# Residual sums held in PSUM for the last two chains of a four-layer conditioned transformer

### Which function is being tuned?

```python
def _ln(x):
    m = jnp.mean(x, axis=-1, keepdims=True)
    v = jnp.mean(jnp.square(x - m), axis=-1, keepdims=True)
    return (x - m) * jax.lax.rsqrt(v + EPS)      # EPS 1e-5 in layers 1 and 2, 1e-6 in layer 3
cond = jax.nn.silu(c) @ wc.T + bc
sh1, sc1, g1, sh2, sc2, g2 = jnp.split(cond, 6, axis=-1)
h = _ln(x) * (1.0 + sc1) + sh1
x = x + g1 * _gqa_attn(h, wq, wk, wv, wo)        # layer 3: x + g1 * (gelu(h @ w1 + b1) @ w2 + b2)
h = _ln(x) * (1.0 + sc2) + sh2
x = x + g2 * _mlp(h, w1, b1, w2, b2)
```

### What was edited?

For chains 7 and 8 a matmul of the identity with x opens each PSUM group, and the branch's product is added to it in the bank. Statistics and xn read the bank; a third group of the statistics, prepared once, adds epsilon to the variance. After xn, `settle` writes x with the next bias added (or picks the own tile) and frees the bank. VectorE in place of ScalarE turns the transposed xn into hT. The last sum is copied from PSUM to x. GpSimd makes the two prepared groups and no longer adds biases for these chains. Two hunks that declare the buffers and the semaphore are left out.

```diff
 LAST_KV_CHAIN = 7
+
+RESIDENT = (7, 8)
+
+
 JOBS = [(l, t) for l in (0, 1) for t in range(TT)] + [(2, OWN)]
 JOB_CHAIN = [2, 2, 3, 4, 5, 5, 6, 7, 8]
...
     def put(point, *stage):
         plan.setdefault(point, []).append(stage)
-        if stage[0] == "norm" and stage[2] and stage[2:] in BIAS_ROWS:
+        if stage[0] == "norm" and stage[2] and stage[2:] in BIAS_ROWS and stage[1] not in RESIDENT:
             plan[point].append(("bias", *stage[1:]))
         if HEAT.get(stage, 0):
             plan[point].append(("heat", *stage))
...
             n = SPARE[use]
             if n >= SPARES:
                 pe.wait_ge(spare_free[n % SPARES], n // SPARES)
+
+        def held_by(m, l, w):
+
+            if w:
+                return "ssm_out" if l == 3 else "out", m, l
+            return "down", m if (m, l) != (len(CHAINS) - 1, 2) else LAST_KV_CHAIN, l - 1
         def masked(v):
             j, g, kt = TICKS[v]
...
                 for i in range(2):
                     pool.memset(vx[i][:, :, HD:HD + 1], 1.0).then_inc(consts_ready, 1)
+            def epsilons():
+
+                for i in range(2):
+                    pool.memset(bn_eps[i][:, :], 0.0).then_inc(pool_step, 1)
+                pool.wait_ge(pool_step, 5)
+                for i in range(2):
+                    pool.memset(bn_eps[i][:, 8:9], 128 * EPS[2 + i]).then_inc(eps_ready, 1)
+
             def gated(l):
                 pool.wait_ge(gates_ready, l // 2 + 1)
...
                     m = s[1]
                     n = CHAINS[m][1]
                     pool.wait_ge(var_ready, STATS[s[1:]] + 1)
-                    pool.tensor_tensor(rstd[m % 2][:, 0:n], ve[m % 2][:, 0:n], minus_half[:, 0:n], ALU.pow).then_inc(rstd_ready, 1)
+                    found = mv[m % 2][:, 0, 1:2] if m in RESIDENT else ve[m % 2][:, 0:n]
+                    pool.tensor_tensor(rstd[m % 2][:, 0:n], found, minus_half[:, 0:n], ALU.pow).then_inc(rstd_ready, 1)
                 elif s[0] == "angles":
                     constants()
+                elif s == ("v", 0, 0):
+                    epsilons()
                 elif s[0] == "rope":
                     i = s[1]
...
                 elif s[0] == "hT":
                     m, l, w = s[1:]
                     n = 128 * CHAINS[m][1]
+                    if m in RESIDENT:
+                        return
                     wait_full(act, *s)
                     act.wait_ge(mod_ready, 1 if (l, w) == (0, 0) else 2)
                     nc.scalar.activation(hT[m][:, 0:n], bank(*s)[:, 0:n], ACT.Identity, bias=mod_shift[:, l, w:w + 1],
...
                 else:
                     nc.vector.tensor_scalar(ve[i][:, 0:n], mv[i][:, 0:n, 1], EPS[l], None, ALU.add).then_inc(var_ready, 1)
+            def pick_own(t, here):
+
+                if t == 0:
+                    return nc.vector.tensor_scalar(x[:, OWN, :], here, sel[:, t:t + 1], None, ALU.mult)
+                return nc.vector.scalar_tensor_tensor(x[:, OWN, :], here, sel[:, t:t + 1], x[:, OWN, :], ALU.mult, ALU.add)
+
+            def resident_statistics(use, w):
+
+                _, m, l = use
+                i, e = m % 2, int(l + w == 3)
+                wait_full(dve, *use)
+                dve.wait_ge(eps_ready, 2)
+                link(nc.vector.bn_stats(bn_eps[e][:, 0:6], bank(*use)[:, 0:D]))
+                nc.vector.bn_aggr(mv[i][:, 0, :], bn_eps[e][:, :]).then_inc(var_ready, 1)
+
+            def settle(m, l, w):
+
+                t = CHAINS[m][0]
+                use = held_by(m, l, w)
+                here = bank(*use)[:, 0:D]
+                if (l, w) == (2, 0):
+                    dve.wait_ge(ld_sel, 16)
+                    last = pick_own(t, here)
+                else:
+                    dve.wait_ge(gated_ready, l + 1)
+                    last = nc.vector.tensor_tensor(x[:, t, :], here, bias_g[(l, w)][:, :], ALU.add)
+                last.then_inc(free(*use), 1)
+
             def update(use, w):
                 _, m, l = use
                 t0, n = CHAINS[m]
+                if m in RESIDENT and l + w < LAYERS:
+                    resident_statistics(use, w)
+                    return
                 if (l, w) in BIAS_ROWS:
-                    for k in before_attention(m) if w == 0 and l < ATT_LAYERS else (m,):
+                    for k in () if m in RESIDENT else before_attention(m) if w == 0 and l < ATT_LAYERS else (m,):
                         dve.wait_ge(xb_ready, BIASED[(k, l, w)] + 1)
                 wait_full(dve, *use)
+                if m in RESIDENT:
+                    nc.vector.tensor_copy(x[:, OWN, :], bank(*use)[:, 0:D]).then_inc(free(*use), 1)
+                    return
                 here = x[:, t0:t0 + n, :]
                 nc.vector.tensor_tensor(here, bank(*use)[:, 0:128 * n].rearrange("p (t f) -> p t f", f=D),
                                         here, ALU.add).then_inc(free(*use), 1)
...
                 if (l, w) == (1, 1):
                     dve.wait_ge(ld_sel, 16)
                     for t in range(t0, t0 + n):
-                        if t == 0:
-                            link(nc.vector.tensor_scalar(x[:, OWN, :], x[:, t, :], sel[:, t:t + 1], None, ALU.mult))
-                        else:
-                            link(nc.vector.scalar_tensor_tensor(x[:, OWN, :], x[:, t, :], sel[:, t:t + 1], x[:, OWN, :],
-                                                                ALU.mult, ALU.add))
+                        link(pick_own(t, x[:, t, :]))
             def stage(s):
                 if s[0] == "max":
...
                     before = [k for k in list(NORMS)[:NORMS[s[1:]]] if k[0] % 2 == i]
                     if before:
                         wait_full(dve, "hT", *before[-1])
-                    for t in range(n):
+                    if m in RESIDENT:
+                        nc.vector.tensor_scalar(xn[i][:, 0, :], bank(*held_by(m, l, w))[:, 0:D], mv[i][:, 0, 0:1], rstd[i][:, 0:1],
+                                                ALU.subtract, ALU.mult).then_inc(xn_ready, 1)
+                        settle(m, l, w)
+                    for t in range(0 if m in RESIDENT else n):
                         if l == 0:
                             last = nc.vector.tensor_scalar(xn[i][:, t, :], x[:, t0 + t, :], rstd[i][:, t:t + 1], None, ALU.mult)
                         else:
                             last = nc.vector.tensor_scalar(xn[i][:, t, :], x[:, t0 + t, :], mv[i][:, t, 0:1], rstd[i][:, t:t + 1],
                                                            ALU.subtract, ALU.mult)
                         last.then_inc(xn_ready, 1)
-                elif s[0] == "hT" and s[2:] == (2, 0):
-
-                    m = s[1]
+                elif s[0] == "hT" and (s[1] in RESIDENT or s[2:] == (2, 0)):
+
+                    m, l, w = s[1:]
                     t0, n = CHAINS[m]
+                    if m in RESIDENT:
+                        wait_full(dve, *s)
+                        nc.vector.tensor_scalar(hT[m][:, 0:128], bank(*s)[:, 0:128], mod_scale[:, l, w:w + 1], mod_shift[:, l, w:w + 1],
+                                                ALU.mult, ALU.add).then_inc(free(*s), 1)
+                        if (l, w) != (2, 0):
+                            return
                     wait_taken(dve, *s)
                     if t0 == 0:
                         dve.wait_ge(ld_sel, 16)
...
                             known.add((m, l, side, i))
                             wait_taken(pe, "rep", m, l, side, i)
+            def residual(s, w):
+
+                m, l = s[1:]
+                wait_free(pe, *s)
+                if m in RESIDENT:
+                    if held_by(m, l, w) in SPARE and held_by(m, l, w)[1] in RESIDENT:
+                        wait_taken(pe, *held_by(m, l, w))
+                    else:
+                        for k in before_attention(m):
+                            pe.wait_ge(xb_ready, BIASED[(k, l, w)] + 1)
+                    mm(bank(*s)[:, 0:D], ident[:, :], x[:, CHAINS[m][0], :], start=True, stop=False)
+
             def tokens(s, turned_in, weight):
-                wait_free(pe, *s)
                 n = CHAINS[s[1]][1]
                 for t in range(n):
-                    last = mm(bank(*s)[:, D * t:D * t + D], turned_in[:, 128 * t:128 * t + 128], weight, start=True, stop=True)
+                    last = mm(bank(*s)[:, D * t:D * t + D], turned_in[:, 128 * t:128 * t + 128], weight,
+                              start=s[0] == "v" or s[1] not in RESIDENT, stop=True)
                 last.then_inc(full(*s), 1)
             def stage(s):
...
                     last.then_inc(full(*s), 1)
                 elif s[0] == "out":
                     m, l = s[1:]
+                    residual(s, 0)
                     wait_taken(pe, "oT", m)
                     pe.wait_ge(gated_ready, l + 1)
                     tokens(s, oT[m % 2], wout[l][:, :])
...
                     m, l = s[1:]
                     wait_taken(pe, "hT", m, l, 0)
```

(9 more changed lines are left out.)

### Where does the old version spend its time?

One profiled execution on the slowest core, in us unless ns is written; L12 is line 12 of the kernel. 1 busy time (PEld: TensorE's weight loads), 2 busy tenths in 40 slices (PEclk: granted clock), 3 DMA queues, 4 the chain that ended last, 5 costly groups with the idle time before them and its releaser, 6 DMA issues.

```text
span 230.7 us, 6181 instructions; the slowest of 8 cores (228.9 to 230.7 us)
## 1 busy us (share of the span) xinstructions
PE 199.1 (86%) x2419; PEld 134.2 (58%) x2419; DVE 145.0 (63%) x394; ACT 142.1 (62%) x290; POOL 47.6 (21%) x97
## 2 busy tenths in 40 slices
PE   0689998999998997996998898999978889997773
PEld 0589544656665664774776665667537664434552
DVE  4788769989979764556578846790625549601231
ACT  7373765987777577563344666679874552777241
POOL 6563000454401020001041120240422100000121
PEclk9999999999999999998589999999999999979999
DMA  3999231000000000000000000000000000000000
GB/s 79 182 364 287 82 80 18 4 5 1 6 1 4 0 6 3 0 3 0 4 0 4 0 4 6 0 4 4 3 0 0 0 3 0 4 0 3 0 1 11
DMA packets 7246, 6.77 MB, mean 29 GB/s; under 512 B 1757, under 2 KB 6194, under 8 KB 7218
## 3 DMA queue, kind: packets, MB, share of 16 engines
q1 hardware_dynamic: 7218, 6.38, 10.1%
HBM read 5.67 MB, written 0.07 MB: 25 GB/s over the span
## 4 chain that ended last, share of the span: by engine, by line
PE 62%; DVE 14%; ACT 10%; issue 5%; DMA 4%; SPq 2%; POOL 2%; DVEq 0%; ACTq 0%
PE o_acc L1214 12%; PE smax L1149 7%; DVE nmax L944 7%; PE st L1194 7%; PE spare L1334 6%; DMA wada<-in_wada 4%; PE spare L1345 3%; PE spare L1381 3%; PE st L1254 3%; ACT probs L721 3%; PE spare L1131 3%; PE smax L1232 2%; PE spare L1261 2%; PE st L1189 2%; PE smax L1154 2%
## 5 line engine op out<-in xcount | busy, mean ns | idle before, releaser
L944 DVE TENSOR_REDUCE nmax<-smax 128x1 f32<-128x512 f32 (+3 forms) x144 | 77.6, 593 | 14.7 <-PE smax L1154 9.4
L721 ACT ACTIVATE probs<-st 128x512 f32<-128x512 f32 x120 | 65.4, 594 | 14.3 <-PE st L1194 10.3
L1149 PE MATMUL smax<-kx,qx 64*128 64x512 bf16 (+3 forms) x144 | 37.8, 355 | 3.5 <-DVE nmax L944 2.5
L1214 PE MATMUL o_acc<-probs,vx 128*9 128x128 f32 x960 | 39.3, 279 | 0.5 <-POOL probs L697 0.4
L1194 PE MATMUL st<-qx,kx 64*128 64x128 bf16 x416 | 32.9, 221 | 1.4 <-ACT probs L721 0.7
L668 POOL TENSOR_TENSOR rstd<-ve,minus_half 128x1 f32<-128x1 f32 (+1 forms) x17 | 10.5, 617 | 91.7 <-DVE ve L912 76.8
L1214 PEld LDWEIGHTS o_acc<-probs,vx 128*9 128x9 f32 x960 | 19.7, 90 | 11.0 <-issue 2.9
L1194 PEld LDWEIGHTS st<-qx,kx 64*128 64x128 bf16 x416 | 21.2, 96 | 8.4 <-ACT probs L721 5.2
L1149 PEld LDWEIGHTS smax<-kx,qx 64*128 64x128 bf16 x144 | 11.3, 94 | 20.2 <-DVE nmax L944 8.7
L1254 PE MATMUL st<-lay_k,ident 128*128 128x256 bf16 x129 | 19.4, 273 | 0.3 <-ACT probs L721 0.3
L775 ACT ACTIVATE kx<-spare,edge 128x512 bf16<-128x512 f32 (+1 forms) x19 | 12.5, 664 | 11.1 <-PE spare L1334 11.0
(11 more groups left out here) (142 smaller groups left out, 293.7 us busy)
## 6 DMA issues: line engine op xcount, KB each, us to landing
wada<-in_wada SPq DMA_DIRECT2D x3, 384.0 KB, 10.1
row<-in_row_vecs SPq DMA_DIRECT2D x1, 896.0 KB, 8.7
wqkv<-in_wqkv SPq DMA_DIRECT2D x3, 192.0 KB, 9.1
qx<-parts SPq DMA_DIRECT2D x12, 48.0 KB
wup<-in_wup SPq DMA_DIRECT2D x2, 256.0 KB, 6.7
wdown<-in_wdown SPq DMA_DIRECT2D x2, 256.0 KB, 7.5
wup<-in_wup SPq DMA_DIRECT2D x1, 341.0 KB
x<-in_x SPq DMA_DIRECT2D x2, 128.0 KB, 2.3
```

The lines of the kernel that those rows point to most:

```text
L721: nc.scalar.activation(probs[:, v % PROB_SLOTS, :], st[v % ST_BANKS][:, :], ACT.Exp, scale=SCALE).then_inc(exp_done, 1)
L944: nc.vector.tensor_reduce(nmax[:, n % NMAX_SLOTS, c:c + 1], smax[i % MAX_BANKS][:, 0:max_keys(j)], AX.X, ALU.max, negate=True).then_inc(sm ...
L1149: last = mm(smax[i % MAX_BANKS][:, 0:n], qx[l % 2][rows_, h % PLACES, q_slice(j)], kx[l % 2][rows_, k_place(l, h), 0:n], start=True, stop= ...
L1214: last = mm(o_acc[VW * r:VW * r + HD + 1, 128 * g:128 * g + 128], vx[l % 2][:, H * kt + R * g + r, :], probs[:, v % PROB_SLOTS, 128 * r:12 ...
```

### How long did it take before?

| | before |
|---|---|
| time, median of 3 | 233.24 us (232.79 to 233.49) |
| span of the profiled execution, slowest core | 230.7 us |
| spans of the 8 cores | 228.9 to 230.7 us |
| TensorE matmul busy | 199.1 us (86%) |
| VectorE busy | 145.0 us (63%) |
| ScalarE busy | 142.1 us (62%) |
| GpSimd busy | 47.6 us (21%) |
| chain that ended last, by engine | PE 62%, DVE 14%, ACT 10%, issue 5%, DMA 4% |
| granted TensorE clock, cores | 0.960 to 0.985 |

### What happened to the run time?

Change in run time: +1.4%.

The changed kernel takes 236.50 us (median of 4, 235.66 to 237.76) against 233.37 us for the kernel before (median of 4, 232.79 to 233.69). The ratio is 1.0139, 95% interval 1.0105 to 1.0172, or 2.5 to 4.0 us more. The change makes the kernel slower.

The account below looks back on a forecast made before the run. Latency of short serial chains was taken to bound both stretches. Chain 7's loss of about +4.0 us and the tail's gain of about -1.3 us gave net +2.7 us: 235.9 us, range 234.2 to 237.4.

Parts of the forecast that it names:

- The second up bank of chain 6 must wait for the held sum, +1.3 us.: Chain 7's stretch: bank, freed by the add at 173.50 before, must wait to about 175.7; chain 7's hT transpose stands behind.
- hT queues behind chain 6's update on VectorE, some +0.8.: Chain 7: its hT moves behind chain 6's whole update on VectorE, claimed to add some +0.8 us more.
- Chain 5's replication waits for the second held bank, then picks and hT queue, +1.7.: Before chain 7's transpose: replication's eviction (0.69 us) must end first, then chain 6's pick, hT and own pick queue: +1.7.
- Two residual matmuls in chain 7, partly exposed, +0.2.: Chain 7: two added residual matmuls, only partly exposed, were claimed to make +0.2 us.
- Nothing of this is absorbed.: Chain 7's delays, sum about +4.0 us, were counted in full in the net of +2.7 us.
- The rival: Slack ahead of the last attention's maxima absorbs chain 7's delays, the tail's 1.3 us gain remains: 231.9 us; faster 0.11.
- Dropping the adds gives -1.6 in the tail.: Chain 8: each of three normalizations loses residual add (0.29 us) and epsilon add (0.15), some 0.5 us with gaps.
- VectorE instead of ScalarE for hT gives -0.3.: Chain 8, tail: scaling hT on VectorE should cost about 0.35 us, like xn, instead of ScalarE's 0.46.
- Three residual matmuls cost +0.6 in the tail.: Chain 8: three residual matmuls behind heat matmuls in TensorE's order, an estimated 0.2 us each.
- the third wait: Chain 5's replication waiting for chain 7's second held bank, then picks and hT queueing on VectorE, claimed at +1.7 us.

### Why was the prediction right in its sum, and which of its terms were not?

**The main cause.** The kernel became slower because chain 7 now keeps its sums in PSUM, in two banks that other chains need. Products take turns in the two banks in list order, and a bank used to be freed by the add that read it first; now it is free only after statistics, GpSimd's power, xn and the write of x. The first product that needed a held bank, chain 6's second up group, then kept TensorE waiting 0.96 us for that write of x. With the two held sums moved to two idle banks, the stretch from chain 7's transpose of the attention rows (oT 7) to chain 8's fell from 42.85 to 39.65 us (38.91 before the change), and the kernel took 233.23 us against 232.75, ratio 1.0028, where the whole change has 236.50 against 233.37, ratio 1.0139.

**The second cause.** hT of chain 7 moved to VectorE, whose list places it behind chain 6's update and statistics. With that hT back on ScalarE the same stretch was 41.65 us (the kernel 235.05 us, ratio 1.0107), and with both edits 38.43 (232.00 us, ratio 0.9957). So 3.2 us go with the held banks and 1.2 us with the queue, and what is left gives back 0.5 us: 3.2 + 1.2 - 0.5 = 3.9, the measured 3.94. The 0.5 us is the dropped adds less the residual matmuls, together with what two further banks give to that stretch; the parts were not measured apart.

**The gain.** In chain 8 nobody else wants the banks and VectorE has nothing else to do. The tail went from 16.45 to 15.13 us. With chain 8 alone changed the kernel took 232.01 us against 232.75, ratio 0.9956 (0.9936 to 0.9976).

The prediction went through these steps:

- *The second up bank of chain 6 must wait for the held sum, +1.3 us.* Right: it began 1.30 us later, and the transpose behind it 1.36 later. The size came out because two things that it did not price cancel: xn ended 0.38 us sooner (3.20 instead of 3.58 us after oT 7), and the bank came free only 0.35 us after that, behind the write of x.
- *hT queues behind chain 6's update on VectorE, some +0.8.* The mechanism is right, the size too small: up of chain 7 was late by 2.49 us, 1.13 more than the transpose, and hT back on ScalarE gave 1.2. The trace before had the size: chain 6's update ended, with its pick, at 177.76 us, 1.13 after hT's start at 176.63. The prediction took 0.8 of it and gave no reason.
- *Chain 5's replication waits for the second held bank, then picks and hT queue, +1.7.* Right in kind, a little large: the delay grew from 2.58 to 4.08 us at the pick of the own tile, by 1.5, and was 3.93 at the split.
- *Two residual matmuls in chain 7, partly exposed, +0.2.* About the right size: the sum after out 7 was first read 1.52 us after oT 7 instead of 1.42, which the first wait hid, and the second pair shows as the growth of the delay from 2.49 to 2.58 us. That is 0.1 us each.
- *Nothing of this is absorbed.* Right: the delay is 3.93 us at the split and 3.94 at chain 8's transpose. The rival, that slack ahead of the maxima would take it up and leave 231.9 us, fell.
- *Dropping the adds gives -1.6 in the tail.* From the sum to xn 1.19 us instead of 1.68, so 0.49 three times, 1.47.
- *VectorE instead of ScalarE for hT gives -0.3.* Wrong: on balance it gave nothing. hT took 409 ns instead of 457, so 0.05 us each time and not 0.11; it was sized at 0.35 us by xn, an operation that read SBUF. And xn, which now reads PSUM, took 410 ns instead of 346, a price that the prediction left out. From xn to up it took 1.36 us instead of 1.35.
- *Three residual matmuls cost +0.6 in the tail.* Wrong: they cost almost nothing. The estimate of 0.2 us each was called a little under half of four passes' 0.61 us, but it is a third of it; and the prediction let each pair of passes delay the sum by about that much. The path from hT's consumer to the sum changed by +0.08 us at the first down (2.84 instead of 2.76), -0.07 at ssm (1.47 instead of 1.54) and +0.09 at the last down (1.92 instead of 1.83), and oT 8 to the sum by +0.02 (1.25 instead of 1.23).

The last two misses cancel, and that is luck: -1.47 for the adds, nothing for hT and +0.12 for the residual matmuls leave about -1.3, the forecast sum. In chain 7 the queue was sized too small by 0.3 us and the third wait too large by 0.2 to 0.4. So the mechanism was right, the closeness of the sum in part luck. The net forecast of 2.7 us stands beside +2.6 by the undisturbed stretches and +3.1 by the medians, 236.5 against the forecast 235.9.

On the price of xn, the Trainium skill ("Perfetto Trace Analysis", section "Optimizing Scalar/DVE Operations") gives VectorE an access overhead of about 60 ns on SBUF and 125 ns on PSUM, as engine-busy times, and puts the profiled latency at about twice these. For xn the traces agree with the difference of the two figures as they stand, and not with twice it: 410 - 346 = 64 ns. For the statistics they do not agree: 295 ns from SBUF, 299 from PSUM. Nor for the pick of the own tile: 341 ns from SBUF, 340 from PSUM.

The Trainium skill ("Perfetto Trace Analysis", section "Matmuls") advises that independent matmul groups rotate through different PSUM banks, so that the eviction of one overlaps the matmuls of the next. The timelines here bear that out from its other side: with the rotation blocked by a held sum, TensorE waited 0.96 us for the bank at chain 6's second up group and 1.39 us at chain 5's replication.

### What carries over to other kernels?

Before a value is left in PSUM to save an add, look up who gets that bank next in the order of the list, and how long the holder will keep it; the saving is one instruction, the price is the whole chain up to the release, for every chain that shares the banks. The same edit gained 1.3 us on a stretch where one chain was alone and lost 3.9 us where three chains shared two banks and one VectorE, so decide it chain by chain. When work moves to an engine that is faster for one operation, read what stands ahead of it in that engine's list at that moment, not the duration of the operation.

### What did the runs show that was not expected?

An extra float32 identity matmul (two passes of 128 columns) ahead of an accumulation that must wait for its input anyway was nearly free in chain 8; in chain 7 the sum was read 0.1 us later each time. In the timeline after, the residual's pair and the projection's pair at chain 8's out:

```profile
216.90 0.39 PE L1200 MATMUL spare<-x,ident 128*128 128x128 f32 x2
...
217.12 0.39 PE L1206 MATMUL spare<-wout,oT 128*128 128x128 f32 x2
```

The projection begins 0.83 us after oT 8 instead of 0.70, but ends 0.39 us later instead of 0.49, so that the sum is read only 0.02 us later. The pair ahead of it seems to take over the start that a pair after an idle gap pays; no run measured that by itself.
